# Up-sampling ahead of the next group's down-sampling in TensorE's program

## The chip, the cores and the metric

One core of a Trainium2 chip runs the kernel. The metric is the device time of one execution in microseconds (us); the median of 3 runs is given.

## The reference

Two layers on `x` of shape (8, 96, 256, 256), float32. Layer 0 is a windowed linear attention and takes the first part of the time; the change does not touch it. Layer 1 normalises by groups, adds a depthwise 5x5 convolution and a three-level Haar wavelet convolution, and a residual:

```python
def _L1_conv_ref(x, base_w, base_b, base_scale, wconv_w, wscale):
    cur = x
    level_coeffs = []
    for i in range(WT_LEVELS):                 # 3
        co = haar2d(cur)                       # ll, lh, hl, hh
        cur = co[:, :, 0]
        flat = co.reshape(B, C * 4, h, w)
        flat = dwconv(flat, wconv_w[i]) * wscale[i]
        level_coeffs.append(flat.reshape(B, C, 4, h, w))
    next_ll = jnp.zeros_like(level_coeffs[-1][:, :, 0])
    for i in reversed(range(WT_LEVELS)):
        co = level_coeffs[i].at[:, :, 0].add(next_ll)
        next_ll = ihaar2d(co)
    base = dwconv(x, base_w) * base_scale + base_b.reshape(1, C, 1, 1)
    return base + next_ll
...
x = x + _L1_conv_ref(_gn(x), ...)
```

## The kernel before

The convolution stage (lines 996 to 1484) works through 192 groups. A group is one channel `c` and four of the eight images (`g` is 0 or 1), so a channel has two groups, and `m, k, g` count them: channel `2m+k`. Rows lie on partitions, in five windows (`WINDOWS`) of 64 rows with a halo, and columns are split into even and odd. Convolutions are matmuls with banded matrices (`mat1` for the base and level 1 together, `mat2` and `mat3` for levels 2 and 3), each in three products of high and low parts (`split`).

Each engine runs its own program over the groups (`loop_groups` calls each engine's `steps`), and semaphores order them:

- TensorE: for group qn, `conv(0)` and `conv(1)` (15 matmuls each into `ps_w[t]`, each behind a wait for `out_ready`, which says that DVE has emptied `ps_w[t]` of the group before), level 3, level 2, `conv(2)` to `conv(4)`, then `sum_down` of the *next* group (10 matmuls into `ps_ll`, L1300, signalling `ll_ready`), then a wait for `next_lo` and the up-sampling (6 matmuls, L1346 and L1348, adding the coarse levels into the windows and signalling `win_ready`).
- ACT: copies `ps_ll` to `ll1` (L1263), takes the high parts of `in2` and `in3` (L1265, L1267), normalises the next group (`norm`, `leading`), copies `ps_3` (L1273), and takes the high parts of `next_ll` (L1277, L1278).
- DVE, in this order: `finish` of window 0 of the group before (L1438, two instructions, window plus bias plus residual into `ob`), `make_in` (waits for `ll1`; L1392, L1395), `finish` of window 1, `split_in` (L1402), `finish` of windows 2 to 4, `make_x1` of a later group (L1369), `trailing` of the next group (L1382, L1385), `up_levels` (L1409 to L1419), `split_next` (L1424, L1426, signalling `next_lo`).
- POOL: builds `mat1`, and `mat2` with `mat3`, from rows that SP loads, once a channel: casts (L1185) and subtractions (L1193). The build of `mat2` and `mat3` starts on `l2_ready` of the channel before (L1205).
- SP: loads of `x` and `y` for three groups ahead (after `make_x1`), stores of `ob` (after `finish`), loads of the matrices' rows.

Of the kernel before, what the change touches and what calls it, by code (L numbers as in the profile page):

```python
# [73 lines left out]
def wt_attention_kernel(nc, x, wqkv_t, wp_t, gamma, beta, base_w, base_b, base_scale, wconv, wscale,  # L74
# [10 lines left out]
    with ExitStack() as ctx:  # L85
# [128 lines left out]
        with ExitStack() as ph:  # L214
# [37 lines left out]
            @block.sync  # L252
            def _(sp):
                for i in range(STATS):
                    if i >= XA:
                        sp.wait_ge(fold.counted, (i - XA + 1) * CHUNKS)
                    sp.dma_start(xst[:, i % XA, :], x_flat[0, :, i * PIECE:(i + 1) * PIECE]).then_inc(x_in[i % XA], 16)
# [738 lines left out]
        with ExitStack() as ph:  # L996
# [73 lines left out]
            GROUPS_C = C * SETS  # L1070
# [15 lines left out]
            def ahead(m, k, g, d):  # L1086
                n = 2 * k + g + d
                return m + n // 4, n // 2 % 2, n % 2
# [122 lines left out]
            def loop_groups(eng, steps):  # L1211

                for k in range(2):
                    for g in range(SETS):
                        steps(0, k, g, 2 * k + g)
                with eng.Fori(1, C // 2 - 1) as m:
                    for k in range(2):
                        for g in range(SETS):
                            steps(m, k, g, None)
                for k in range(2):  # L1220
                    for g in range(SETS):
                        steps(C // 2 - 1, k, g, GROUPS_C - 4 + 2 * k + g)
# [63 lines left out]
            @block.tensor  # L1286
            def _(pe):
                mm = nc.tensor.matmul

                def split(out_, w, xx, start, stop):  # L1290

                    mm(out_, w[HI], xx[HI], start=start, stop=False)  # L1292
                    mm(out_, w[HI], xx[LO], start=False, stop=False)  # L1293
                    return mm(out_, w[LO], xx[HI], start=False, stop=stop)  # L1294

                def sum_down(qn, g):
                    pe.wait_ge(z_lo, qn * WINDOWS + WINDOWS)
                    for t in range(WINDOWS):
                        for h in (HI, LO):
                            last = mm(ps_ll[:], down_sb[:, t, :], zb[g][h][:, t, :, 2:2 + HALF], start=t + h == 0,  # L1300
                                      stop=t + h == WINDOWS)
                    last.then_inc(ll_ready, 1)

                def steps(m, k, g, n):
                    qn = m * 4 + (2 * k + g)

                    def conv(t):
                        pe.wait_ge(out_ready, qn * WINDOWS + (LEAD + t + 1 - WINDOWS))
                        for d in range(TAPS):
                            split(ps_w[t][:], [mat1[k][h][:, d, :] for h in range(2)],  # L1310
                                  [zb[g][h][:, t, :, d:d + HALF] for h in range(2)], d == 0, False)

                    def level(ps, mat, src, width):
                        for s in range(2):
                            for d in range(TAPS):
                                last = split(ps[:, s, 0:IMGS * width], [mat[h][:, s, d, :] for h in range(2)],
                                             [src[h][:, s, :, d:d + width] for h in range(2)], d == 0, d == TAPS - 1)
                        return last

                    pe.wait_ge(mat1_ready, m * 2 + (k + 1))  # L1320
                    for t in range(2):
                        conv(t)
                    pe.wait_ge(mat23_ready, m * 2 + (k + 1))
                    pe.wait_ge(in3_lo, qn + 1)
                    for s in range(2):
                        for d in range(TAPS):
                            both = (ps_3[:, s, :], mat3[HI][:, s, d, :], in3_hl[:, :, s, :, d:d + HALF // 4])
                            high = (ps_3[:, s, 0:IMGS * HALF // 4], mat3[LO][:, s, d, :],
                                    in3_hl[:, HI, s, :, d:d + HALF // 4])
                            if d == TAPS - 1:  # L1330
                                mm(*high, start=False, stop=False)  # L1331
                            last = mm(*both, start=d == 0, stop=d == TAPS - 1)  # L1332
                            if d < TAPS - 1:
                                mm(*high, start=False, stop=False)  # L1334
                    last.then_inc(l3_ready, 1)
                    pe.wait_ge(in2_lo, qn + 1)
                    level(ps_2, mat2, in2_p, HALF // 2).then_inc(l2_ready, 1)
                    for t in range(2, WINDOWS):
                        conv(t)
                    if n is None or n + 1 < GROUPS_C:  # L1340
                        sum_down(qn + 1, ahead(m, k, g, 1)[2])
                    pe.wait_ge(next_lo, qn + 1)
                    for t in range(WINDOWS):
                        upper, lower = t < UPPER, t >= WINDOWS - LOWER
                        if upper:
                            last = mm(ps_w[t][:], up_sb[:, t, :], next_a[:], start=False, stop=not lower)  # L1346
                        if lower:
                            last = mm(ps_w[t][:], up_sb[:, UPPER + t - (WINDOWS - LOWER), :], next_b[:], start=False,  # L1348
                                      stop=True)
                        last.then_inc(win_ready, 1)  # L1350

                pe.wait_ge(down_set, 5)
                pe.wait_ge(zeroed, N_ZERO)
                sum_down(0, 0)
                loop_groups(pe, steps)

            @block.vector
# [179 lines left out]
```

## Time and profile before

| | |
|---|---|
| median of 3 runs | 11089.34 us (11088.98 to 11091.86) |
| the profiled execution | 11089.43 us |
| its span | 11087.6 us |
| TensorE (PE) busy | 10521.8 us, 95% |
| VectorE (DVE) busy | 9222.0 us, 83% |
| ScalarE (ACT) busy | 7175.4 us, 65% |
| GpSimd (POOL) busy | 3609.4 us, 33% |
| groups of the convolution stage | 192 |

Busy time counts modelled, overlapping matmuls, so a busy TensorE is not one at its peak. The chain of waits, the list of waits by engine, and the timeline of each engine over two groups show what the change meets. In a timeline a row is a start in us from the span's start, a length in us, the engine, the line, the operation with its tiles, and a count where rows are merged; a bracket gives the idle time before it and what ended that.

### The profile page before, as it was taken

The numbers are of one execution on the slowest core, as the hardware profiler recorded it, in microseconds if no ns is written. First come the engines' busy times: TensorE is split into PE (matmuls) and PEld (weight loads), VectorE is DVE, ScalarE is ACT, GpSimd is POOL, SyncE is SP. The second block draws the span as 40 slices with busy tenths as digits, with TensorE's granted clock in tenths as the row PEclk, the third lists the DMA queues.
The fourth block names the chain that finished last, engine by engine and source line by source line (L and its number), as shares of the span: only waits on it lengthen the run. The fifth ranks groups of instructions, "written<-read, shape, count | busy, mean of one in ns | idle before, by whom it ended". The sixth has DMA issues, their size and how long they took to land. (4 is left out here: it accounts for less than half of the span.)

```text
span 11087.6 us, 205333 instructions
## 1 busy us (share of the span) xinstructions
PE 10521.8 (95%) x66084; PEld 8954.3 (81%) x66084; DVE 9222.0 (83%) x16479; ACT 7175.4 (65%) x11852; POOL 3609.4 (33%) x3715
## 2 busy tenths in 40 slices
PE   4999999999999999999969999999999999999999
PEld 4888888888888888888758888888888888888887
DVE  6999989899998999988867777777777777777777
ACT  4777777777777777778745555555555555555554
POOL 3444444444443444444322222222222222222222
PEclk9999999999999999999989999999999999999999
DMA  5333333233333323322267777777777777777775
GB/s 185 132 99 119 110 107 133 85 133 95 122 120 98 120 97 125 114 81 80 63 129 156 156 153 154 155 154 153 152 155 155 156 154 153 155 154 153 152 153 124
DMA packets 1162861, 1453.43 MB, mean 131 GB/s; under 512 B 215391, under 2 KB 1125023, under 8 KB 1125279
## 3 DMA queue, kind: packets, MB, share of 16 engines
q1 hardware_dynamic: 1161055, 1442.80, 51.5%
q10 hardware_dynamic: 1376, 6.13, 0.1%
q8 instruction: 119, 1.95, 0.1%
q14 instruction: 311, 2.55, 0.1%
HBM read 1040.11 MB, written 408.56 MB: 131 GB/s over the span
## 5 line engine op out<-in xcount | busy, mean ns | idle before, releaser
L1438 DVE SCALAR_TENSOR_TENSOR ob<-ps_w,prm,x 64x512 f32<-64x512 f32 x1920 | 1440.4, 750 | 1048.9 <-PE ps_w L1346 1010.1
L1292 PE MATMUL ps_w<-zb,mat 128*128 128x512 f32 x4800 | 1927.2, 401 | 107.4 <-DVE ob L1438 107.4
L1294 PE MATMUL ps_w<-zb,mat 128*128 128x512 f32 x4800 | 1907.7, 397 | 0.0
L1293 PE MATMUL ps_w<-zb,mat 128*128 128x512 f32 x4800 | 1907.6, 397 | 0.0
L634 POOL CAST xn_hi<-xs 96x512 fp32r<-96x512 f32 x1024 | 843.0, 823 | 3107.5 <-PE ps_qkv L659 2253.1
L1243 ACT ACTIVATE z<-x,prm 64x384 f32<-64x384 f32 (+1 forms) x3072 | 1815.9, 662 | 58.8 <-DVE x L1369 51.0
L1185 POOL CAST mat<-raw 128x1280 fp32r<-128x1280 f32 (+1 forms) x288 | 393.8, 1385 | 4048.4 <-DMA raw<-vec 2318.0
L657 PE MATMUL ps_qkv<-wqkv_hi,xn_hi 96*128 96x288 f32 x4096 | 1388.4, 339 | 37.3 <-POOL xn_lo L636 19.9
L636 POOL TENSOR_TENSOR xn_lo<-xs,xn_hi 96x512 fp32r<-96x512 f32 x1024 | 1365.0, 1333 | 82.2
L1292 PEld LDWEIGHTS ps_w<-zb,mat 128*128 128x128 f32 x4800 | 904.0, 188 | 402.4 <-DVE ob L1438 184.6
L658 PE MATMUL ps_qkv<-wqkv_lo,xn_hi 96*128 96x288 f32 x4096 | 1212.8, 296 | 0.0
L659 PE MATMUL ps_qkv<-wqkv_hi,xn_lo 96*128 96x288 f32 x4096 | 1211.1, 296 | 0.0
L584 ACT ACTIVATE tok<-ps_qkv 128x1152 f32<-128x1152 f32 x1024 | 1161.6, 1134 | 0.0
L552 ACT ACTIVATE att<-ps_t 96x512 f32<-96x512 f32 x1024 | 608.5, 594 | 804.6 <-PE ps_t L702 804.6
L687 PE MATMUL ps_g<-tok 128*104 128x97 f32 x8192 | 948.5, 259 | 160.9 <-DVE tok L795 160.8
L1294 PEld LDWEIGHTS ps_w<-zb,mat 128*128 128x128 f32 x4800 | 902.0, 188 | 228.5
L1293 PEld LDWEIGHTS ps_w<-zb,mat 128*128 128x128 f32 x4800 | 901.9, 188 | 210.3
L679 PE MATMUL ps_num<-kv_sb,q_sb 104*128 104x104 f32 x8192 | 1061.1, 272 | 0.0
L695 PE MATMUL ps_f<-att,wp_sb 96*96 96x512 f32 x2048 | 1053.4, 595 | 6.9 <-DVE f_cur_b L176 3.1
L679 PEld LDWEIGHTS ps_num<-kv_sb,q_sb 104*128 104x128 f32 x8192 | 1016.3, 192 | 0.0
L687 PEld LDWEIGHTS ps_g<-tok 128*104 128x104 f32 x8192 | 834.6, 172 | 223.8 <-DVE tok L795 220.6
L786 DVE TENSOR_REDUCE ss<-sq 128x64 f32<-128x768 f32 x1024 | 964.7, 942 | 18.1 <-ACT sq L579 17.6
(196 smaller groups left out, 23299.6 us busy)
## 6 DMA issues: line engine op xcount, KB each, us to landing
xst<-in_x SPq DMA_DIRECT2D x96, 2048.0 KB, 13.8
xs<-in_x SPq DMA_DIRECT2D x128, 1536.0 KB, 8.9
y_scratch<-ys SPq DMA_DIRECT2D x128, 1536.0 KB, 9.5
out<-ob SPq DMA_DIRECT2D x768, 208.0 KB
xb<-in_x SPq DMA_DIRECT2D x576, 256.0 KB
yb<-y_scratch SPq DMA_DIRECT2D x576, 256.0 KB
raw<-vec SPq DMA_DIRECT2D x192, 320.0 KB, 4.2
raw<-vec SPq DMA_DIRECT2D x384, 160.0 KB, 3.9
```

Of the source, the lines that this page charges most:

```text
L584: s_.activation(tok[:, slot].rearrange("p g (t c) -> p g t c", t=3)[:, :, :, 0:C], ps_qkv[:, :, 0:3 * C].rearrange("p g (t c) -> p g t c", ...
L636: nc.gpsimd.tensor_tensor(lo, pixels(xs, k, j), hi.bitcast(F32), ALU.subtract).then_inc(xlo_ready, 1)
L657: mm(o, hi, wqkv_hi[:], start=True, stop=False)
L658: mm(o, hi, wqkv_lo[:], start=False, stop=False)
L659: last = mm(o, lo, wqkv_hi[:], start=False, stop=True)
L679: last = mm(ps_num[:, g, 0:QR], q_sb[:, slot, g * 128:(g + 1) * 128], kv_sb[:, g // 2, :], start=True, stop=True)
L687: last = mm(ps_g[0:QR, w * GW:(w + 1) * GW], tok[:, slot, g, PART:PART + QR], tok[:, slot, g, 2 * PART:2 * PART + GW], start=g % 2 == 0, s ...
L1243: last = nc.scalar.activation(z[q * WROWS:(q + 1) * WROWS, ts, b, :], x1[slot(k, g)][rows, pairs, b, q::2], ACT.Identity, scale=prm[k][row ...
L1292: mm(out_, w[HI], xx[HI], start=start, stop=False)
L1293: mm(out_, w[HI], xx[LO], start=False, stop=False)
L1294: return mm(out_, w[LO], xx[HI], start=False, stop=stop)
L1438: last = v.scalar_tensor_tensor(out=ob[p:p + WROWS, t // 2].rearrange("p b w -> p (b w)")[:, q::2], in0=ps_w[t][q * WROWS:(q + 1) * WROWS, ...
```

## The change

TensorE's `steps` issues `sum_down` of the next group after the up-sampling of this one, instead of ahead of the wait for `next_lo`. Nothing else is changed: the same matmuls, semaphores and waits, on the same engines.

```diff
                     for t in range(2, WINDOWS):
                         conv(t)
-                    if n is None or n + 1 < GROUPS_C:
-                        sum_down(qn + 1, ahead(m, k, g, 1)[2])
                     pe.wait_ge(next_lo, qn + 1)
                     for t in range(WINDOWS):
                         upper, lower = t < UPPER, t >= WINDOWS - LOWER
@@ -1348,6 +1346,8 @@
                             last = mm(ps_w[t][:], up_sb[:, UPPER + t - (WINDOWS - LOWER), :], next_b[:], start=False,
                                       stop=True)
                         last.then_inc(win_ready, 1)
+                    if n is None or n + 1 < GROUPS_C:
+                        sum_down(qn + 1, ahead(m, k, g, 1)[2])
 
                 pe.wait_ge(down_set, 5)
```

## Rows read from the trace of the kernel before

**Rows 1.** The page: span, and busy time of each engine (share of span, instructions).

```profile
span 11087.6 us, 205333 instructions
...
PE 10521.8 (95%) x66084; PEld 8954.3 (81%) x66084; DVE 9222.0 (83%) x16479; ACT 7175.4 (65%) x11852; POOL 3609.4 (33%) x3715
```

**Rows 2.** Stretch inside the convolution stage: length, busy by engine, PEclk, DMA share, GB/s.

```profile
6600.00:10500.00 3900.00, 3822.19 (x19422) 3176.97 (x19421) 3017.90 (x4408) 2169.92 (x3723) 964.72 (x1096) 1.00 0.71 154
```

**Rows 3.** Waits, same stretch: engine, line, waited for, total us, times, longest.

```profile
POOL mat L1185 <- PE ps L1294: 1253.5, 69, 18.9
...
DVE ob L1438 <- PE ps_w L1346: 723.9, 138, 7.4
...
DVE next_a L1424 <- ACT next_a L1277: 96.3, 138, 0.7
PE ps_w L1292 <- DVE ob L1438: 77.8, 138, 0.6
```

**Rows 4.** Timeline of PE from one quiet group's end over two groups.

```profile
8045.92 2.53 PE L1300 MATMUL ps_ll<-zb,down_sb 128*128 128x512 f32 x10
8048.30 0.86 PE L1346 MATMUL ps_w<-next_a,up_sb 128*128 128x512 f32 x3
...
8050.45 0.51 PE L1292 MATMUL ps_w<-zb,mat 128*128 128x512 f32 x1 [0.60 <-DVE ob L1438]
8050.80 0.40 PE L1293 MATMUL ps_w<-zb,mat 128*128 128x512 f32 x1
...
8054.09 0.40 PE L1292 MATMUL ps_w<-zb,mat 128*128 128x512 f32 x1
...
8074.25 2.56 PE L1300 MATMUL ps_ll<-zb,down_sb 128*128 128x512 f32 x10
8076.65 0.86 PE L1346 MATMUL ps_w<-next_a,up_sb 128*128 128x512 f32 x3
...
8104.95 0.86 PE L1346 MATMUL ps_w<-next_a,up_sb 128*128 128x512 f32 x3
```

**Rows 5.** Timeline of ACT: the copy of `ps_ll`.

```profile
8048.49 0.60 ACT L1263 ACTIVATE ll<-ps_ll 128x512 f32<-128x512 f32 x1 [7.77 <-PE ps_ll L1300]
```

**Rows 6.** Timeline of DVE in the loud group.

```profile
8048.89 1.51 DVE L1438 SCALAR_TENSOR_TENSOR ob<-ps_w,prm,x 64x512 f32<-64x512 f32 x2 [7.40 <-PE ps_w L1346]
8050.32 0.75 DVE L1392 TENSOR_TENSOR in<-ll 128x256 f32<-128x256 f32 x2
...
8051.63 1.52 DVE L1438 SCALAR_TENSOR_TENSOR ob<-ps_w,prm,x 64x512 f32<-64x512 f32 x2
...
8064.23 1.74 DVE L1385 TENSOR_TENSOR zb<-z,zb 128x512 fp32r<-128x512 f32 x1
8065.89 1.74 DVE L1382 SCALAR_TENSOR_TENSOR zb<-z,mask,zb 128x512 fp32r<-128x512 f32 x1
8067.55 0.95 DVE L1409 TENSOR_TENSOR sum<-s 128x256 f32<-128x256 f32 x1
...
8073.21 1.13 DVE L1426 TENSOR_TENSOR next_b<-next_ll,next_b 64x512 fp32r<-64x512 f32 x1
```

**Rows 7.** Timeline of DVE in the quiet group ahead of it.

```profile
8037.15 0.41 DVE L1409 TENSOR_TENSOR sum<-s 128x256 f32<-128x256 f32 x1
...
8040.80 0.69 DVE L1426 TENSOR_TENSOR next_b<-next_ll,next_b 64x512 fp32r<-64x512 f32 x1
```

**Rows 8.** Timeline of DVE in the other channel's loud group.

```profile
8119.69 1.88 DVE L1385 TENSOR_TENSOR zb<-z,zb 128x512 fp32r<-128x512 f32 x3
...
8129.38 1.13 DVE L1426 TENSOR_TENSOR next_b<-next_ll,next_b 64x512 fp32r<-64x512 f32 x1
```

**Rows 9.** Timeline of POOL in the two loud groups.

```profile
8064.00 3.09 POOL L1185 CAST mat<-raw 128x1280 fp32r<-128x1280 f32 x2 [18.20 <-PE ps L1294]
8067.27 8.37 POOL L1193 TENSOR_TENSOR mat<-raw,mat 128x256 fp32r<-128x256 f32 x10 [0.18 <-POOL mat L1185]
...
8120.65 3.70 POOL L1185 CAST mat<-raw 128x1280 fp32r<-128x1280 f32 x2 [17.93 <-PE ps L1294]
```

## The prediction, made before the change was run

> **What bounds the kernel now.** I read the page first: TensorE is busy 95% of the span [rows 1]. The table of stretches says that in the convolution stage it is busy 3822 of 3900 us, at a granted clock of 1.00 [rows 2], so one asks for the missing 78 us. The view of waits puts all 77.8 us on one wait, the first convolution matmul (L1292) on DVE's `finish` (L1438), 138 times in 138 groups; DVE waits 723.9 us for TensorE's `win_ready` [rows 3]. By these means DVE has 5.2 us of slack per group and TensorE is the bound.
>
> The means hide an alternation, which the timelines show. POOL builds mat2 and mat3 once a channel, from the end of level 2 of each second group (69 times in 138 groups, [rows 3]). Groups with the build are called loud here, the others quiet. In the quiet group DVE's `split_next` (L1426) ends at 8041.49 [rows 7], 4.43 us before TensorE's last `conv` gives way to `sum_down` at 8045.92 [rows 4]. In the loud group it ends at 8074.34 [rows 6], 0.09 us *after* that point (8074.25, [rows 4]); there only `sum_down`'s 2.40 us hide `next_lo`. The other channel's loud group ends 0.48 us earlier in its group (8130.51 less 8104.95 is 25.56, against 8074.34 less 8048.30, 26.04; [rows 4, 6, 8]).
>
> **The change part by part.** Nothing is added or removed; ten matmuls and two waits change places. Call U the start of a group's up-sampling; now U comes 2.4 us earlier in TensorE's program.
>
> *What is gained on TensorE.* Convolution matmuls follow each other at 0.235 us (14 steps in 3.29 us, 8050.80 to 8054.09; [rows 4]). Six up-sampling matmuls end at U+1.41, but `conv(0)` starts at U+2.15 and its second matmul 0.35 later instead of 0.235: 0.74 and 0.115 lost, 0.85 in this group. The group that follows a loud one loses 0.05 less, as the periods show (8048.30 to 8076.65 is 28.35, to 8104.95 again 28.30; [rows 4]). With `sum_down` in between, `conv(0)` would start at U+1.41+2.38 = U+3.79. `finish(0)` ends at U+2.10 (8048.89 and 1.51, [rows 6]). This wait is gone, with its cover of 1.7 us.
>
> *What is late next, on `conv(1)`.* `make_in` stands on DVE ahead of `finish(1)`, and it waits for `ll1`, which waits for `sum_down`. Until now that was done before U. From the start of `sum_down` to ACT's copy is 2.57 us (8045.92 to 8048.49) and the copy takes 0.60 [rows 4, 5]. A semaphore costs 0.05 by the nearest row (DVE's 8050.40 to TensorE's 8050.45, [rows 4, 6]). So `make_in` starts at U+1.41+2.57+0.60+0.05 = U+4.63, where it was U+2.02. `finish(1)` starts 1.31 later and takes 1.52 [rows 6]: U+7.46, on TensorE U+7.51. `conv(0)` is through at U+3.79+15x0.235 = U+7.32. A wait of 0.19 and a restart of 0.115 take the place of the 0.85. Bounds: without the wait 7.32, with a slow wake-up of DVE of 0.1 more 7.61; I take 7.51.
>
> *The rest of DVE and ACT.* All that follows `make_in` on DVE, and ACT's `in2`, `in3`, `norm` and `leading` chained to it, keep their distances: 2.61 us later after U. TensorE's later work, and with it POOL's trigger, moves by 7.51+0.115-5.79 = 1.84 (5.79 is 8054.09 less 8048.30, [rows 4]). `in3_lo` is still ahead of level 3, which starts two convolutions after U+3.8; `finish(2)` to `finish(4)` likewise. SP's stores and loads hang on `finish` and `make_x1` and move by the same 2.61; I cost them at nothing: DVE's waits in the list are for `win_ready` and 0.7 us each for ACT's `next_a`, none for a load [rows 3]. If that cover were gone, `make_x1` would wait for `xy_in` and the chain below would lengthen by as much in each loud group.
>
> *TensorE's period if nothing else waits.* From `conv(1)` to the end of `conv(4)` is 20.16 us (8054.09 to 8074.25, [rows 4]): 7.51+0.115+20.16 = 27.79 in place of 28.35.
>
> *Where `next_lo` now falls.* Up-sampling waits for it, without `sum_down` in front. Quiet group: 4.43 us of lead become 4.43-2.61 plus the 1.84 by which TensorE itself is later, so 3.7; hidden. Loud group: 26.04+2.61 = U+28.65 at unchanged contention, beyond 27.79. So TensorE waits in each loud group.
>
> *Contention with POOL moves.* In the loud group DVE instructions with two SBUF inputs take turns with POOL's and end later: L1382 took 1.74, L1409 0.95 against 0.41 in a quiet group, L1426 1.13 against 0.69 [rows 6, 7]. At present two casts and five subtractions are met (in the other channel four, as L1385 there slipped in ahead of the first cast: 1.88 for three, [rows 8]; that channel's 0.48 is the price of one subtraction met). POOL's first cast comes at 8064.00, U+15.70 [rows 9], and would come at U+17.54. The second L1385 is issued about 0.61 ahead of the third at 8064.23, at U+15.32 [rows 6], and would be at U+17.93. The cast would thus be asked for 0.39 ahead of the *second* L1385, where now it is 0.23 ahead of the *third*. The casts then fall on the second and third L1385, and the subtractions on L1382, L1409, L1411, L1412, L1424 and L1426: six. One more than in the channel at 26.04, two more than in the other. Bounds: if DVE keeps the turn for its second L1385, as the other channel shows for a lead of 0.23, the count is five and `next_lo` falls at U+28.65; with six it is U+29.13; with seven U+29.61. I take six, since a lead of 0.28 gave POOL the turn (8067.27 ahead of L1409 at 8067.55, [rows 6, 9]).
>
> The Trainium skill (SBUF — State Buffer, section "Who interferes with whom") says that issue order decides which of VectorE and GpSimd blocks the other, for the whole instruction. The cast at 8120.65, ahead of an L1385 that was not held up, speaks against this being strict [rows 8, 9]. By the strict rule the six subtractions, and the forecast below, would be certain; by the row they are only the likelier count.
>
> **The sum.** Loud: 29.13+0.05 = 29.18. The up-sampling then restarts from a wait, so the quiet group after it is 27.79+0.115 = 27.90. Pair: 57.08, against 56.65 now (8048.30 to 8104.95, [rows 4]): +0.43. There are 192 groups and so 95 loud ones (the first channel's matrices are built ahead): +41 us. The profiled execution took 11089.43 us (span 11087.6, 1.8 around it), 0.1 from the median of 11089.34. So 11130 us. TensorE's gain of 1.07 per pair is given back, and a little more, by a wait for DVE.
>
> **The rivals.**
> - *DVE keeps the turn for the second L1385*: five subtractions, 28.70+27.90 = 56.60, -0.05 per pair, 11084 us; where it does so for one channel of two, 11107. For it: the third L1385 of the other channel [rows 8]. Against: the longer lead.
> - *The wait for `next_lo` is hidden after all*: 27.79+27.79 = 55.58, -1.07 per pair over 96 pairs, 10986 us. For it: 5.2 us mean slack of DVE [rows 3], and a contended chain that might shrink when POOL is met at another place. Against: it would take 0.9 us off a chain that is already 0.09 late.
> - *One subtraction more*, on the slower side of the forecast: if the cast is asked for ahead of the *first* L1385 as well (U+17.33), all of L1385's three, L1382 and the rest are met, seven in all: +0.48 in each loud group, +46 us, 11176. It decides from a trigger 0.2 us earlier or a DVE 0.2 us later than worked out; a slow wake-up of DVE from its new wait would do it.
> - That the order does not change is no rival, since TensorE runs its program in order.
>
> **How the numbers follow.** Forecast (11118 to 11145 around 11130) 0.55; DVE keeps the turn, in one or both channels, 0.20; hidden after all 0.11; one more subtraction 0.10; anything else, slower, 0.04. The range from 11080 to 11182 takes in the first, second and fourth. A measurement of this kernel can tell about 0.2%, 22 us, from no change: 11067 to 11111 is the same. Faster 0.12 (hidden, and a bit of the second); same 0.19; slower 0.69.
>
> **What the profile after would show.** Each step has its row. The wait of L1292 on L1438 shrinks from 0.60 to about 0.2 and moves to the sixteenth convolution matmul. DVE's wait for L1346 gives way to one of 2.5 us at L1392 for ACT's `ll1`. L1346 waits about 1.4 us for L1426 in loud groups only, none in quiet ones. Up-sampling starts 57.1 us apart over a pair, and L1385 in the loud group rises over 2.95 for three (two casts met). The forecast is wrong if L1346 doesn't wait, or if DVE's chain from L1392 to L1426 in the loud group is not about 24.5 us (it is 24.02 now, 8050.32 to 8074.34, [rows 6]).

## The result, and the profile after

The changed kernel takes 11061.88 us (median of 12 runs) against 11089.27 us of the kernel before in the same sessions: a ratio of 0.9973 (95% interval 0.9965 to 0.9982), 27 us faster. The forecast was 11130 us and slower; the range began at 11080. Its direction was wrong.

The page and the table of stretches, kernel after:

```profile
span 11059.8 us, 205333 instructions
...
PE 10538.7 (95%) x66084; PEld 8946.0 (81%) x66084; DVE 9242.7 (84%) x16479; ACT 7168.6 (65%) x11852; POOL 3679.7 (33%) x3715
```

```profile
6600.00:10500.00 3900.00, 3854.10 (x19517) 3185.56 (x19516) 3049.70 (x4431) 2179.14 (x3741) 1026.49 (x1104) 1.00 0.71 155
```

Of the 78 us that TensorE lacked in this stretch [rows 2], 46 remain. The waits in the same stretch, kernel after (engine, line, waited for, total us, times, longest):

```profile
DVE in L1392 <- ACT ll L1263: 352.5, 139, 2.6
DVE ob L1438 <- PE ps_w L1344: 338.7, 138, 4.3
...
PEld ps_w L1292 <- DVE ob L1438: 66.2, 139, 0.5
PE ps_w L1344 <- DVE next_b L1426: 39.7, 69, 1.3
```

Against [rows 3], three things have moved. TensorE's wait for `finish` (77.8 us on L1292) is gone from the list for PE; what is left of it is short, stands ahead of `conv(1)`, and shows at the weight load alone (PEld, 66.2). DVE waits 2.5 us a group for ACT's `ll1`. And the up-sampling (L1344 now) waits for `next_lo`, 39.7 us, in 69 groups, the loud ones. If all 69 had waited the longest, 1.30 us, it would be 90.

Timeline of PE, kernel after, over one quiet group (8006.38 to 8034.23) and one loud one (to 8062.42):

```profile
8006.38 0.97 PE L1344 MATMUL ps_w<-next_a,up_sb 128*128 128x512 f32 x3 [1.30 <-DVE next_b L1426]
8007.89 2.54 PE L1300 MATMUL ps_ll<-zb,down_sb 128*128 128x512 f32 x10
...
8034.23 0.86 PE L1344 MATMUL ps_w<-next_a,up_sb 128*128 128x512 f32 x3
8035.63 2.53 PE L1300 MATMUL ps_ll<-zb,down_sb 128*128 128x512 f32 x10
...
8041.28 0.39 PE L1294 MATMUL ps_w<-zb,mat 128*128 128x512 f32 x1
8041.73 0.50 PE L1292 MATMUL ps_w<-zb,mat 128*128 128x512 f32 x1
8042.06 0.40 PE L1293 MATMUL ps_w<-zb,mat 128*128 128x512 f32 x1
...
8062.42 0.97 PE L1344 MATMUL ps_w<-next_a,up_sb 128*128 128x512 f32 x3 [0.28 <-DVE next_b L1426]
8063.93 2.56 PE L1300 MATMUL ps_ll<-zb,down_sb 128*128 128x512 f32 x10
```

`conv(1)` starts at 8041.73, 7.50 after U (8034.23) and 0.45 behind the matmul ahead of it, where 0.235 is usual: this is its new wait. Two waits for `next_lo` stand here, 1.30 and 0.28 us. The first ends a loud group in which POOL got its turn early, the second one in which DVE kept it. DVE and POOL in those two groups, kernel after; first DVE's timeline:

```profile
7994.48 4.00 DVE L1385 TENSOR_TENSOR zb<-z,zb 128x512 fp32r<-128x512 f32 x3
7998.41 1.22 DVE L1382 SCALAR_TENSOR_TENSOR zb<-z,mask,zb 128x512 fp32r<-128x512 f32 x1
...
8005.21 1.12 DVE L1426 TENSOR_TENSOR next_b<-next_ll,next_b 64x512 fp32r<-64x512 f32 x1
...
8038.83 0.76 DVE L1392 TENSOR_TENSOR in<-ll 128x256 f32<-128x256 f32 x2 [2.50 <-ACT ll L1263]
...
8051.54 1.89 DVE L1385 TENSOR_TENSOR zb<-z,zb 128x512 fp32r<-128x512 f32 x3
8053.34 1.75 DVE L1382 SCALAR_TENSOR_TENSOR zb<-z,mask,zb 128x512 fp32r<-128x512 f32 x1
8055.01 1.47 DVE L1409 TENSOR_TENSOR sum<-s 128x256 f32<-128x256 f32 x1
...
8061.24 1.13 DVE L1426 TENSOR_TENSOR next_b<-next_ll,next_b 64x512 fp32r<-64x512 f32 x1
```

and POOL's:

```profile
7994.67 3.27 POOL L1185 CAST mat<-raw 128x1280 fp32r<-128x1280 f32 x2 [16.48 <-PE ps L1294]
7998.12 8.79 POOL L1193 TENSOR_TENSOR mat<-raw,mat 128x256 fp32r<-128x256 f32 x10 [0.18 <-POOL mat L1185]
...
8051.73 4.48 POOL L1185 CAST mat<-raw 128x1280 fp32r<-128x1280 f32 x2 [17.42 <-PE ps L1294]
8056.39 7.95 POOL L1193 TENSOR_TENSOR mat<-raw,mat 128x256 fp32r<-128x256 f32 x10 [0.18 <-POOL mat L1185]
```

In both groups the first cast is issued 0.19 us after the first L1385, and so 0.41 ahead of the second. In the first group the three L1385 take 4.00 us: POOL's two casts held up the second and the third. In the second group they take 1.89, as if POOL were not there, and the two casts take 4.48 instead of 3.27: POOL waited through all three, and its casts met L1382 (1.75) and L1409 (1.47). From there four subtractions are met instead of six, and `next_lo` comes at U+28.14 (8062.37) instead of U+29.16 (8006.33, its U being 17.50 ahead of the cast).

The sum closes with these two. A pair with the early turn takes 29.21+27.85 = 57.06 us, a pair in which DVE keeps the turn 28.19+27.86 = 56.05 (28.19 is 8034.23 to 8062.42), against 56.65 before. The first is the forecast's pair (57.08). Over the whole trace 27 of the 95 loud groups are of the first kind and 68 of the second: 27x0.41 - 68x0.60 = -30 us; the spans differ by 27.8.

### The profile page after: what moved, and what is told of

Its sections match the earlier page's. It is cut to its first block and busy times, and to the rows that moved or that the text cites. A ratio compares the mean times of both kernels' runs of the same rounds, so it can differ in the third digit from the quotient of the medians.

```text
span 11059.8 us, 205333 instructions
## 1 busy us (share of the span) xinstructions
PE 10538.7 (95%) x66084; PEld 8946.0 (81%) x66084; DVE 9242.7 (84%) x16479; ACT 7168.6 (65%) x11852; POOL 3679.7 (33%) x3715
## 5 line engine op out<-in xcount | busy, mean ns | idle before, releaser
L1292 PE MATMUL ps_w<-zb,mat 128*128 128x512 f32 x4800 | 1925.6, 401 | 8.6
L1185 POOL CAST mat<-raw 128x1280 fp32r<-128x1280 f32 (+1 forms) x288 | 464.7, 1631 | 3947.6 <-DMA raw<-vec 2351.3
L1292 PEld LDWEIGHTS ps_w<-zb,mat 128*128 128x128 f32 x4800 | 903.0, 188 | 302.9 <-DVE ob L1438 91.0
L1263 ACT ACTIVATE ll<-ps_ll 128x512 f32<-128x512 f32 x192 | 114.8, 598 | 1373.4 <-PE ps_ll L1300 1373.4
```

## The experiments

Measured times are medians; the kernel before, beside them, was at 11087.96 to 11089.46 us. A ratio stands with its 95% interval.

**e1 and e5: no builds, in either order.** The build in the loop is replaced by a bare semaphore increment. One build, for channel 0, stands ahead of the loop instead (not shown here), and its matrices serve all channels, so a part of the result is left out:

```diff
-                        build([(mat2, raw2[:, :, ::-1], "p s d m -> p (s d) m"),
-                               (mat3, raw3[:, :, ::-1], "p s d m -> p (s d) m")],
-                              mat23_hi, mat23_ready, m * 2 + (k + 1))
+                        pool.wait_ge(mat1_ready, m * 2 + (k + 1))
+                        pool.sem_inc(mat23_ready, 1)
```

> The changed order, with mat2 and mat3 built once, for channel 0, and their semaphore raised without work for the others: levels 2 and 3 of the other channels use channel 0's matrices (that part of the result is left out). POOL then does nothing while DVE is in trailing, up_levels and split_next. Theory 1 (the loud groups' wait of L1344 comes from DVE and POOL taking turns): next_lo falls at about U+24.1 in every group, L1344 never waits, every group takes 27.8 us, the pair 55.6 instead of 56.65 before the change, so 11089 - 96 x 1.05 = 10988 us. Theory 2 (the late copy of ll alone makes DVE late, turns are a side matter): L1344 still waits in half of the groups, and the time stays within 20 us of the changed kernel's 11062.

> The order before the change, with mat2 and mat3 built once, for channel 0, as in the first experiment (levels 2 and 3 of the other channels use channel 0's matrices; that part of the result is left out). Theory 1: before the change no wait of TensorE comes from the turns of DVE and POOL, each group is bound by conv(0)'s wait for finish(0), 28.33 us, and the time stays at 11089 us within 15. Theory 2 (the builds slow the kernel in either order, by memory traffic or otherwise): it falls by tens of us, as in the first experiment.

Measured: e1 10982.24 us (ratio 0.9905, 0.9888 to 0.9921), e5 11087.98 us (1.0001, 0.9991 to 1.001). Without the builds the new order is worth 106 us; with them 27. In the old order the builds cost nothing. In the list of waits of e1 no PE wait is left in the stretch, and a pair takes 55.51 us. So what the change would give without turns is what the rival "hidden after all" had (10986 us), and the missing 80 us are the loud groups' wait with its restart: 27x(57.06-55.51) + 68x(56.05-55.51) = 79 us.

**e2 and e9: the build started after `trailing`, in either order.**

```diff
                         pool.wait_ge(l2_ready, m * 4 + (2 * k + 1))
                         pool.sem_inc(pool_turn, 1)
+                        pool.wait_ge(z_lo, m * (4 * WINDOWS) + (2 * k + 1) * WINDOWS)
+                        pool.sem_inc(pool_turn, 1)
```

> The changed order, and POOL's build of mat2 and mat3 starts only when DVE has finished trailing of that group (a wait for z_lo behind the one for l2_ready). Nothing is left out. Theory 1: the casts now meet only L1409 and L1411, subtractions L1412, L1424 and L1426; L1382 and the three L1385 run at their own 0.74 and 0.68; next_lo falls at about U+26.6, under TensorE's own U+27.8, and L1344 never waits: 27.8 us a group, 10988 us, as without the build. Theory 2: L1344 waits as before, about 11062 us. A third possibility: the build ends so late that it meets the next group's make_in, and conv(1) waits longer: then L1292 waits over 0.5 us in quiet groups and part of the 74 us is lost.

> The order before the change, with POOL's build of mat2 and mat3 started only when trailing of that group is done (the wait for z_lo). Nothing is left out. Theory 1: 11089 us within 15, as next_lo was hidden behind sum_down already and each group waits for finish(0). Theory 2 (the late build is a gain of its own, whatever the order): 11089 - 78 = 11011 us, the gain that it gave in the changed order.

(e6, the same kernel as e9, gave no result.)

Measured: e2 10983.78 us (0.9905, 0.9889 to 0.9922), e9 11087.06 us (0.9999, 0.999 to 1.0009). The full work is done and the time is e1's. DVE in a loud group of e2 (lines are two higher than in the kernel after, L1387 being L1385 there):

```profile
8075.73 1.88 DVE L1387 TENSOR_TENSOR zb<-z,zb 128x512 fp32r<-128x512 f32 x3
8077.54 0.73 DVE L1384 SCALAR_TENSOR_TENSOR zb<-z,mask,zb 128x512 fp32r<-128x512 f32 x1
8078.20 0.41 DVE L1411 TENSOR_TENSOR sum<-s 128x256 f32<-128x256 f32 x1
8078.64 1.23 DVE L1413 TENSOR_TENSOR up<-sum 128x128 f32<-128x128 f32 x1
8079.80 1.34 DVE L1414 TENSOR_TENSOR up<-sum 128x128 f32<-128x128 f32 x1
...
8083.85 1.13 DVE L1428 TENSOR_TENSOR next_b<-next_ll,next_b 64x512 fp32r<-64x512 f32 x1
```

The casts now meet the two short instructions of `up_levels` (1.23 and 1.34, in the quiet group 0.29 and 0.28), L1411 runs at its own 0.41 (as L1409 in [rows 7]), and only one subtraction is met in `split_next`. `next_lo` comes at U+26.6, ahead of TensorE. Theory 2 of e9 falls: the late build gives 78 us in the new order and 1 in the old.

**e3 and e7: `finish` of window 1 ahead of `make_in`**, alone and with e2's wait.

```diff
-                        finish(qn - 1, mb, kb, gb_, (0,))
+                        finish(qn - 1, mb, kb, gb_, (0, 1))
                     make_in(qn)
-                    if before:
-                        finish(qn - 1, mb, kb, gb_, (1,))
```

> The changed order, and on DVE finish of window 1 moved ahead of make_in, into the time in which DVE now waits 2.5 us for ll. Nothing is left out. Theory 1: conv(1) no longer waits (finish(1) ends at U+3.6, conv(1) starts at U+7.3), and all that follows make_in on DVE comes 1.5 us earlier, so next_lo in the loud group falls at about U+26.7 to 27.2, under TensorE's 27.5, and every group takes 27.5 us: 192 x (28.325 - 27.5) = 158 us less than before the change, 10931 us. If only the wait of conv(1) is cured and next_lo still waits: 10 to 20 us under 11062.

> The changed order, finish of window 1 ahead of make_in, and the late build. Nothing is left out. Theory (in the third experiment the wait of conv(1) was cured, but make_x1's gain was eaten by the wait of L1382 for ACT and the trigger, 0.32 us earlier, put seven subtractions in DVE's way): with the late build the three L1385 run at their own time, next_lo falls at about U+26.2 in the loud group, under TensorE's 27.5, no wait of TensorE is left, and every group takes 27.5 us: 11089 - 192 x 0.82 = 10932 us. If the order of finish itself costs something that the turns do not explain: over 10984 us, the time of the late build alone.

Measured: e3 11220.62 us (1.012, 1.0103 to 1.0137), e7 10925.13 us (0.9853, 0.9837 to 0.987). Both theories for e3 fell: it was expected at 10931, or 10 to 20 us under 11062, and is 131 us slower than the kernel before (about half of that is TensorE's clock, see the last section). The waits of e3:

```profile
DVE ob L1438 <- PE ps_w L1344: 319.0, 135, 4.0
DVE in L1392 <- ACT ll L1263: 173.6, 135, 2.6
...
PE ps_w L1344 <- DVE next_b L1426: 143.6, 67, 2.2
DVE zb L1382 <- ACT zb L1256: 136.3, 134, 1.1
```

`conv(1)`'s wait is cured: no wait of L1292 stands in the list. But DVE's advance ends at ACT, which still hangs on `make_in`: L1382 now waits 1.0 us for `leading`, and `trailing` starts at U+16.65, where it started without the edit. POOL's trigger, tied to TensorE, came 0.32 earlier and was there ahead of the *first* L1385. DVE and POOL in a loud group of e3, two timelines:

```profile
8009.68 0.75 DVE L1382 SCALAR_TENSOR_TENSOR zb<-z,mask,zb 128x512 fp32r<-128x512 f32 x1 [1.02 <-ACT zb L1256]
8010.35 4.54 DVE L1385 TENSOR_TENSOR zb<-z,zb 128x512 fp32r<-128x512 f32 x3
8014.81 1.22 DVE L1382 SCALAR_TENSOR_TENSOR zb<-z,mask,zb 128x512 fp32r<-128x512 f32 x1
...
8021.61 1.12 DVE L1426 TENSOR_TENSOR next_b<-next_ll,next_b 64x512 fp32r<-64x512 f32 x1
```

```profile
8010.21 3.00 POOL L1185 CAST mat<-raw 128x1280 fp32r<-128x1280 f32 x2 [17.54 <-PE ps L1294]
```

Two casts and seven subtractions are met, `next_lo` comes at U+29.7 in all 95 loud groups, and L1344 waits 2.14 us in each (143.6 in 67). This is the third rival of the prediction, "one more subtraction", which had U+29.61. With the late build (e7) the same order of `finish` gives 58.7 us more than e2: 192 groups x (0.19+0.115), the term worked out for `conv(1)`, is 58.6. e7 is the fastest version, 164 us under the kernel before; in its list of waits none of PE or PEld is left; DVE and ACT still wait, for TensorE or for each other, without delaying it.

**e4, e8, e11, e12: other orders of the windows in `leading` and `trailing`**, to see when DVE hands over the turn. The edit of e4 on DVE (ACT's `leading` goes through the same order); the others have their own tuple:

```diff
-                    for t in range(WINDOWS):
-                        dve.wait_ge(z_hi, qn * WINDOWS + t + 1)
+                    for i, t in enumerate((0, 1, 4, 2, 3)):
+                        dve.wait_ge(z_hi, qn * WINDOWS + i + 1)
```

> The changed order, and leading and trailing work through the windows in the order 0, 1, 4, 2, 3 instead of 0 to 4, so that a masked L1382 stands between the first and the second L1385. Nothing is left out. The cast is still asked for during the first L1385. Theory 1a (DVE keeps its turn only through a run of like instructions, POOL gets it where the instruction changes): POOL's first cast gets its turn ahead of that L1382 in every loud group, six subtractions are met, next_lo falls at U+29.15 in all of them, the pair takes 57.06, 11128 us. Theory 1b (the turn falls by chance, as 27 of 95 loud groups of the changed kernel show): a mixture, 11035 to 11075 us.

> The changed order, with leading and trailing through the windows in the order 1, 2, 3, 0, 4, so that the three L1385 come first and the two masked L1382 last. Nothing is left out. The cast is asked for at U+17.50, now during the second L1385. Theory 1a (DVE can keep its turn only from one instruction to a like one): either POOL gets the turn ahead of the third L1385, six subtractions, next_lo at U+29.15, or DVE keeps it for the third and loses it at L1382, five subtractions, U+28.65; no group at U+28.14. Pair 57.06 or 56.56, so between 11080 and 11128 us. Theory 1b (turns by chance): some groups at U+28.14, and a time under 11080 us.

> The changed order, with leading and trailing through the windows in the order 1, 2, 3, 4, 0: as in the eighth experiment, with the two L1382 exchanged. Nothing is left out. Theory A (the L1382 of window 4 is the instruction ahead of which POOL always gets its turn, as in the changed kernel and in the fourth experiment): the casts fall on the two L1382, five subtractions, next_lo at U+28.65, about 11085 us. Theory B (it is where the trigger falls in DVE's run that decides): as the eighth experiment, next_lo at U+26.56 and about 10985 us.

> The changed order, with leading and trailing in the order 0, 1, 2, 4, 3. Nothing is left out. Theory A (POOL always gets its turn ahead of the L1382 of window 4): casts on it and on the L1385 of window 3, or on the second L1385 and on it: five or six subtractions, next_lo at U+28.65 or U+29.15, none at U+28.14 or below, 11085 to 11130 us. Theory B: some groups at U+28.14 or below, under 11085 us.

Measured: e4 11133.43 us (1.004, 1.0026 to 1.0055), e8 10984.55 (0.9907, 0.989 to 0.9923), e11 10981.79 and e12 11080.89 (both without an interval). `next_lo` falls at U+29.16, 26.56, 26.56 and 28.61, in each run alike in every loud group. With nothing left out, e8 and e11 thus reach the time of e2 by an exchange of windows alone: their casts, too, come as late as L1411. DVE in one of them each, first e4, then e8, then e12:

```profile
8081.48 1.74 DVE L1382 SCALAR_TENSOR_TENSOR zb<-z,mask,zb 128x512 fp32r<-128x512 f32 x1
8083.14 2.88 DVE L1385 TENSOR_TENSOR zb<-z,zb 128x512 fp32r<-128x512 f32 x2
```

```profile
8071.87 1.89 DVE L1385 TENSOR_TENSOR zb<-z,zb 128x512 fp32r<-128x512 f32 x3
8073.68 1.40 DVE L1382 SCALAR_TENSOR_TENSOR zb<-z,mask,zb 128x512 fp32r<-128x512 f32 x2
8075.01 0.41 DVE L1409 TENSOR_TENSOR sum<-s 128x256 f32<-128x256 f32 x1
8075.45 1.23 DVE L1411 TENSOR_TENSOR up<-sum 128x128 f32<-128x128 f32 x1
```

```profile
8059.42 1.28 DVE L1385 TENSOR_TENSOR zb<-z,zb 128x512 fp32r<-128x512 f32 x2
8060.62 1.74 DVE L1382 SCALAR_TENSOR_TENSOR zb<-z,mask,zb 128x512 fp32r<-128x512 f32 x1
8062.29 1.74 DVE L1385 TENSOR_TENSOR zb<-z,zb 128x512 fp32r<-128x512 f32 x1
```

POOL in e8's group:

```profile
8072.72 5.08 POOL L1185 CAST mat<-raw 128x1280 fp32r<-128x1280 f32 x2 [16.84 <-PE ps L1294]
```

The price of the count is shown: six subtractions in e4 give U+29.16 and 11133 us (29.13 and 11130 in the forecast, which took this count), five in e12 give U+28.61 and 11081 (28.65 and 11084 for the rival). e4 is thus the forecast's case, made certain by an exchange of windows.

What decides the turn is not. e4 and e12 fit theory 1a (POOL gets it where the instruction changes) and theory A (ahead of window 4's L1382), e12's time being 4 us under the band of A. e8 refutes 1a: there the first cast, issued at 8072.72 during the second L1385, waited through the third L1385, two L1382 and L1409, until L1411, which was issued 0.03 us after L1409's end and not ahead of it; e11 refutes A with the same figure. A fixed lead is no rule either, as the kernel after shows both outcomes at the same 0.41. This stays open.

**e10: the changed kernel again.**

> The changed kernel once more, for its trace. If the turn is decided by something fixed in the program, the same 27 of 95 loud groups lose it ahead of the second L1385 (next_lo at U+29.15); if by chance, other groups and another count, with about 1.0 us of loud period per group that changes, so 11054 to 11064 us as the runs of the changed kernel spread.

Measured: 11039.64 us, without an interval, below the 11054 to 11064 that was expected. L1344's waits, kernel e10:

```profile
PE ps_w L1344 <- DVE next_b L1426: 29.3, 69, 1.3
```

With 1.30 us for an early turn and 0.28 otherwise, 39.7 us in the kernel after make 20 of 69 in the stretch ((39.7-69x0.28)/1.02), and 29.3 here make 10. The whole traces have 27 of 95 and 10 of 95. The same program, run again, gave another count, and the span of 11037.8 fits it: 17 groups at 1.01 us are 17 of the 22 us between the two spans, and 2.7 us lie ahead of the first up-sampling (at 5667.30 and 5664.61). The outcome is not fixed in the program. Nor is it an even chance: in the kernel after, 26 of the 27 early turns stand in the second group of an odd channel and one in that of an even channel (7 and 3 in e10).

## Why the prediction was wrong, step by step

*Right.* The bound and the alternation of loud and quiet groups: e5 and e9 show that in the old order nothing but `conv(0)`'s wait for `finish(0)` counted. `make_in` at U+4.63: 4.60 (8038.83). `conv(1)` at U+7.51: 7.50; its price by e7 against e2. The cast at U+17.54: 17.50 (8051.73). TensorE's own period, 27.79 and 27.90: 27.75 in e2 and 27.86 behind a restart. Where POOL got the turn, the rest of the sum held as well: a pair of 57.06 us against 57.08. That `next_lo` is then late in the loud group only: 69 waits of L1344, none in quiet groups.

*Wrong.* One step: "I take six, since a lead of 0.28 gave POOL the turn". At a lead of 0.41 DVE kept the turn in 68 of 95 loud groups; why it did so is not known. The sign that the prediction itself named shows it: from L1392 to the end of L1426 DVE took 23.54 us in such a group (8038.83 to 8062.37), not the 24.5 of the forecast. The step rested on the row of L1409, which is one case, of a subtraction ahead of an L1409 and not of a cast ahead of an L1385; it was taken as a rule. The nearer rows were those with two L1385 in succession, one channel's lost and the other's kept [rows 6, 8]; they gave no ground to lean either way.

*Mis-sized.* That rival counted five subtractions, since it let DVE keep the turn for the second L1385 only. DVE kept it for the second and the third, so four were met, U+28.14 and not 28.65: one subtraction, 0.51 us in a loud group, 48 us if in all. With 28.14 in its place the rival would have given 11089 - 95x0.60 = 11032 us, and the range would have begun there instead of at 11080. The mixture that was measured lies between that and the forecast's 11130.

The Trainium skill (SBUF — State Buffer, "Who interferes with whom") has the blocking last for a whole instruction; that agrees with the trace: after POOL's casts at 8051.73 to 8056.21 the L1409 at 8055.01 ended at 8056.48. Its rule that issue order decides who blocks held in e4 and e3 and not in 68 of 95 groups of the changed kernel, nor in e11, e12 and e8; in e8 a cast issued at 8072.72 waited through four DVE instructions issued after it. The measurement decides.

## What to carry to other kernels

Before moving work on the busy engine, ask in each kind of group, not in the mean, what the moved work was hiding; here ten matmuls hid a result that was late in every second group only. When two engines take turns at a resource and the outcome is worth more than the effect that is forecast, give both outcomes their full run, to the last instruction that can be passed, before setting the range. A third engine's trigger is part of the change: one wait that starts POOL 2.5 us later (U+20.0 in e2) was worth more in the new order (78 us) than the reordering that was meant to gain (27 us), and nothing in the old one (e9).

## What was not expected of the hardware

*The turn is not settled by the program.* See e10 against the kernel after: 10 and 27 early turns in 95 loud groups, 22 us apart in span.

*A wait of 2.1 us cost TensorE its clock for a while in e3.* Of its 131 us only part is the longer wait. The table of stretches of e3 at two of its waits for `next_lo` (PEclk is the third figure from the end):

```profile
8020.00:8023.00 3.00, 0.84 (x4) 0.41 (x3) 2.32 (x2) 0.98 (x2) 2.18 (x3) 1.00 0.74 136
8023.00:8026.00 3.00, 3.00 (x14) 2.38 (x14) 2.53 (x4) 0.00 (x0) 0.00 (x0) 1.00 0.00 2
...
8078.00:8081.00 3.00, 0.89 (x2) 0.80 (x3) 2.04 (x2) 0.36 (x1) 1.50 (x2) 0.83 0.55 101
8081.00:8084.00 3.00, 3.00 (x9) 2.31 (x9) 2.91 (x4) 0.00 (x0) 0.00 (x0) 0.60 0.11 33
```

TensorE waited about 2.15 us in both. Around the first the granted clock stayed at 1.00; it fell during the second (0.83 in that stretch) and was 0.60 over the 3 us behind it, a mean of the levels of 1.2 and 2.4 GHz, and nine matmuls ran where 14 had. The quiet group that follows took 29.0 to 29.2 us in 45 of 95 cases, 29.10 in the mean, and 27.6 in the others; the granted clock was down at the start of those 45 and of no other. TensorE's waits ahead of both kinds are alike (2.10 to 2.20 us), so what decides is not shown. 45x1.50 us is 68 of the 131 us. In the kernel after, a wait of 1.30 us left the clock at 1.00:

```profile
8003.00:8006.00 3.00, 2.08 (x9) 1.32 (x8) 2.29 (x3) 1.26 (x2) 3.00 (x5) 1.00 1.06 197
8006.00:8009.00 3.00, 2.62 (x11) 2.15 (x12) 1.82 (x3) 0.00 (x0) 0.91 (x1) 1.00 0.48 87
```
